# A transformer block followed by a recurrence: preparation reordered, tile 0's post stage reordered, work moved to GpSimd, clock products in two more tiles

## What was changed

- Preparation: the first six tiles (not four) are loaded and normalised first; statistics of the rest, the query's parts, the modulation and the steps of a pair stand at other places in each queue; key chunks 2 to 5 are taken by other pairs. The loads of the last two thirds of `w_ada` go to another queue.
- From pair 4 on GpSimd normalises the tiles, and from pair 3 on it squares the modulated rows (both were ScalarE's).
- Square roots: three Newton steps become one with fitted constants and one of third order, with two operations fewer.
- Tile 1's attention (beside tile 0's post stage) has tables of its own, and its query parts and tile 2's come earlier.
- `spare` adds products from slot 42 of tile 13 on, but not in slots with turns or feed-forward products.

```diff
-CHUNKS = {2: (0,), 3: (1,), 4: (2, 3), 5: (4,), 6: (5,), 7: (6,)}
-FIRST = 4
+CHUNKS = {2: (0,), 3: (1,), 4: (2,), 5: (3,), 6: (4, 5), 7: (6,)}
+FIRST = 6
@@ parts
-    if n + 3 >= 2 and live(n + 3):
+    if n + 3 >= 3 and live(n + 3):
         query(n + 3, t + LEAD)
-    if t >= TOK - LEAD + Q1[0] and live(n + 3):
+    if n == -2 and t >= TOK - LEAD:
+        for at in FIRST_QUERY.get(t + LEAD - TOK, ()):
+            query(2, at)
+        for at in STACK_1.get(t + LEAD - TOK, ()):
+            att(1, at)
+    if n == -1:
+        for at in STACK_2.get(t + LEAD, ()):
+            att(2, at)
+    if t >= TOK - LEAD + (Q1[0], UNIT_AT[0], 0)[max(0, -n)] and live(n + 3):
         att(n + 3, t + LEAD - TOK)
@@ tables
+TAIL = 42
+HEAVY = {Z_TURN, T2_TURN, *WO, *F1, *Y1_TURN, *F2, *O_TURN}
+FIRST_UNIT_AT = (4, 4, 4, 4, 5, 8, 12, 12, 18, 18, 18, 21, 21, 21, 21, 22, 22, 22, 24, 24, 24, 27, 29, 31, 32, 32, 32,
+                 32, 36, 37, 38, 40)
...
@@ spare
+    if n + (t >= TAIL) >= TILES - 2:
+        return [] if t + LEAD in HEAVY else [3, 3]
@@ gpsimd
+            def normal(m, e):
+                i = 2 * m + e
+                pool.wait_ge(s["t1_pe"], i - 1)
+                g.tensor_scalar(xn[:, e, :], x_all[:, i, :], alpha_all[:, i:i + 1], beta_all[:, i:i + 1],
+                                ALU.mult, ALU.add).then_inc(s["xn_g"], 1)
             def prepare(m, left):
+                if m > 1 and left == 2:
+                    for e in range(2):
+                        normal(m + 2, e)
+                if m > 1 and left:
+                    pool.wait_ge(s["t1T_a"], m + 2)
+                    pool.wait_ge(s["ss_pe"], m + 1)
+                    t1 = t1T[:, 2 * m + 2:2 * m + 4, :, :]
+                    g.tensor_tensor(t1sq[:], t1, t1, ALU.mult).then_inc(s["ss_g"], 1)
                 if left:
                     clips(m + 1)
+                if m == 1:
+                    logs_b(1, FIRST, TILES - FIRST)
...
-                if m == 0:
-                    query(0, Q_FACTOR)
-                    query(1, Q_FACTOR)
+                if m in (0, 2):
+                    query(m // 2, Q_FACTOR)
@@ scalar, prepare
-                if left:
-                    modulated(m + 1)
-                    norms(m + 1)
                 if m:
+                    if left:
+                        modulated(m + 1)
+                        if m == 1:
+                            norms(m + 1)
                     kev(m - 1, 1)
...
-                if left == 2:
-                    normal(m + 2, 0)
...
-                if left == 2:
-                    normal(m + 2, 1)
...
+                if m < 2:
+                    for e in range(2):
+                        normal(m + 2, e)
+                if m == PAIRS - 1:
+                    for at in Q1:
+                        att(1, at)
@@ vector, rsqrt (heads in the same way)
-                for _ in range(3):
-                    link(v.scalar_tensor_tensor(t_, y_, -0.5, y_, ALU.mult, ALU.mult))
-                    link(v.tensor_tensor(t_, t_, x_, ALU.mult))
-                    link(v.scalar_tensor_tensor(y_, t_, 1.5, y_, ALU.add, ALU.mult))
+                link(v.scalar_tensor_tensor(t_, y_, -FIRST_A, y_, ALU.mult, ALU.mult))
+                link(v.tensor_tensor(t_, t_, x_, ALU.mult))
+                link(v.scalar_tensor_tensor(y_, t_, FIRST_B, y_, ALU.add, ALU.mult))
+                link(v.scalar_tensor_tensor(t_, y_, CUBIC, y_, ALU.mult, ALU.mult))
+                link(v.tensor_tensor(t_, t_, x_, ALU.mult))
+                link(v.scalar_tensor_tensor(t_, t_, -1.25 / CUBIC, t_, ALU.add, ALU.mult))
+                link(v.scalar_tensor_tensor(y_, t_, 1.875, y_, ALU.add, ALU.mult))
```

More of the change, by code:

```diff
@@ L172, with by_slot @@
 EARLY_FILL = (25,)
-SCORE_UNITS = {at: [u for u, x in enumerate(UNIT_AT) if x == at] for at in UNIT_AT}
-EXPS = {at: [u for u, x in enumerate(EXP_AT) if x == at] for at in EXP_AT}
-OUTPUT_CHUNKS = {at: [k for k, x in enumerate(CHUNK_AT) if x == at] for at in CHUNK_AT}
+TAIL = 42
+HEAVY = {Z_TURN, T2_TURN, *WO, *F1, *Y1_TURN, *F2, *O_TURN}
+FIRST_UNIT_AT = (4, 4, 4, 4, 5, 8, 12, 12, 18, 18, 18, 21, 21, 21, 21, 22, 22, 22, 24, 24, 24, 27, 29, 31, 32, 32, 32,
+                 32, 36, 37, 38, 40)
+FIRST_EXP_AT = (10, 10, 10, 10, 10, 10, 12, 18, 20, 22, 22, 22, 24, 24, 24, 28, 28, 28, 28, 28, 29, 29, 29, 34, 34,
+                35, 35, 35, 37, 37, 37, 43)
+FIRST_CHUNK_AT = (10, 14, 15, 15, 15, 15, 16, 16, 16, 16, 16, 16, 16, 17, 21, 21, 22, 22, 22, 24, 24, 24, 24, 24, 24,
+                  24, 24, 24, 31, 31, 31, 31, 31, 31, 31, 32, 32, 32, 33, 33, 35, 35, 37, 37, 37, 37, 37, 37, 38, 38,
+                  38, 38, 38, 38, 38, 40, 45, 46, 48, 48, 49, 57, 57, 57)
+FIRST_QUERY = {0: (*Q_PE, Q_BIAS), 1: (Q_SQUARE,), 2: (Q_SUM,), 3: (Q_FACTOR,), 9: Q_SCALE}
+STACK_1 = {0: (QT[0],), 1: (QT[1],), 4: (QE[1], QE_V[1])}
+STACK_2 = {14: (Q1[0],), 15: (Q1[1],), 16: (QR,), 17: (Q2,), 18: (Q3,), 58: (QT[0],), 60: (QE[0], QE[1])}
+def by_slot(table):
+    return {at: [k for k, x in enumerate(table) if x == at] for at in table}
+SCORE_UNITS, FIRST_UNITS = by_slot(UNIT_AT), by_slot(FIRST_UNIT_AT)
+EXPS, FIRST_EXPS = by_slot(EXP_AT), by_slot(FIRST_EXP_AT)
+OUTPUT_CHUNKS, FIRST_CHUNKS = by_slot(CHUNK_AT), by_slot(FIRST_CHUNK_AT)
 def spare(n, t):
@@ L202 @@
 LOG_STEP = 0.5 * math.log(2.0) * 2.0 ** -23
-MAGIC = float(0x5F3759DF)
+MAGIC = float(0x5F1FFFF9)
+FIRST_A, FIRST_B = 0.703952253, 0.703952253 * 2.38924456
+CUBIC = math.sqrt(0.375)
 def build(nc, x, cond, w_q, b_q, w_k, b_k, w_v, b_v, w_o, b_o, w_f1, b_f1, w_f2, b_f2, w_ada, b_ada,
@@ L366, in _ @@
             sp.dma_start(wq[:], w_q.rearrange("(c p) n -> p c n", p=P)).then_inc(s["wq_in"], 16)
+            for c in range(DC):
+                sp.dma_start(wada[c][:, 2 * D:6 * D], w_ada[c * P:(c + 1) * P, 2 * D:6 * D]).then_inc(s["ada_in"], 16)
             for dst, w in ((wo, w_o), (wx, w_x)):
@@ L503, in prepare @@
                     pool.wait_ge(s["v_g"], 2 * m + e + 1)
-                if m == 0:
-                    query(0, Q_FACTOR)
-                    query(1, Q_FACTOR)
-            logs(0, 0, FIRST)
+                if m in (0, 2):
+                    query(m // 2, Q_FACTOR)
+            logs_a(0, 0, FIRST)
+            logs_b(0, 0, FIRST)
             restart()
             clips(0)
-            logs(1, FIRST, TILES - FIRST)
+            logs_a(1, FIRST, TILES - FIRST)
             restart()
@@ L631, in normal @@
             def normal(m, e):
-                if m == 2 and e == 0:
+                if m == FIRST // 2 and e == 0:
                     act.wait_ge(s["st_g"], 4)
@@ L701, in prepare @@
             def prepare(m, left):
-                if left:
-                    modulated(m + 1)
-                    norms(m + 1)
-                if m:
-                    kev(m - 1, 1)
+                if m:
+                    if left:
+                        modulated(m + 1)
+                        if m == 1:
+                            norms(m + 1)
+                    kev(m - 1, 1)
+                if m == 2:
+                    att(0, Q2)
+                ks = [(kc, u) for kc in CHUNKS.get(m, ()) for u in range(4)]
@@ new lines, in prepare @@
+                if m and left:
+                    sums(m + 1)
+                stacked(m, 0, 0)
+                stacked(m, 1, 0)
+                stacked(m, 0, 1)
+                stacked(m, 1, 1)
+                if m == 0:
+                    logs(1, FIRST, TILES - FIRST)
+                if m == 2:
+                    for at in QE:
+                        att(0, at)
+                if left:
+                    squares(m + 1, 0)
+                if m == 0:
+                    query(0, Q_SQUARE)
@@ L707, in prepare @@
+                if ks:
+                    first_exp(*ks[0])
+                if left:
+                    squares(m + 1, 1)
                 if m == 0:
                     query(1, Q_SQUARE)
-                stacked(m, 0, 0)
-                if left:
-                    sums(m + 1)
-                stacked(m, 1, 0)
-                stacked(m, 0, 1)
-                if left == 2:
-                    normal(m + 2, 0)
-                stacked(m, 1, 1)
-                if left == 2:
-                    normal(m + 2, 1)
@@ L719, in prepare @@
[L719 to L729, removed]
+                if ks:
+                    first_exp(*ks[1])
                 kev(m, 0)
@@ L731, in prepare @@
                 if m == 1:
-                    for at in QE:
+                    for at in Q1:
                         att(0, at)
+                if m < 2:
+                    for e in range(2):
+                        normal(m + 2, e)
+                if m == PAIRS - 1:
+                    for at in Q1:
+                        att(1, at)
                 for kc, u in ks[2:]:
@@ L746, in _ @@
             sums(0)
+            modulated(1)
             for e in range(2):
                 squares(0, e)
-            query(0, Q_SQUARE)
```

(158 more changed lines are left out.)

18 lines of the change are left out of this document (7 added, 11 removed).

## The program it belongs to

```python
ada = t_emb @ w_ada + b_ada
sh_msa, sc_msa, g_msa, sh_mlp, sc_mlp, g_mlp = split(ada, 6)
xn = layer_norm(logmap0(x)); xm = expmap0(xn * (1 + sc_msa) + sh_msa)
q, k, v = (_to_heads(plin(xm, w, b)) for w, b in ...)      # plin(x) = expmap0(logmap0(x) @ w + b)
attn = softmax(logmap0(q) @ logmap0(k).T / 4)
out_h = expmap0(attn @ logmap0(v))
x1 = mobius_add(x, expmap0(g_msa * logmap0(plin(_from_heads(out_h), w_o, b_o))))
xm = expmap0(layer_norm(logmap0(x1)) * (1 + sc_mlp) + sh_mlp)
ff = plin(plin(xm, w_f1, b_f1), w_f2, b_f2)
x = x + mobius_add(x1, expmap0(g_mlp * logmap0(ff)))       # layer 0
h_t = tanh(x_t @ Wx + b + h_{t-1} @ Wh);  out = x + h      # layer 1, 1024 steps in a row
```

## The kernel as it stood

| | |
|---|---|
| median of 3 runs | 1280.72 us (1279.97 to 1280.88) |
| the profiled execution | 1285.81 us, its span 1284.0 us |
| busy: PE / DVE / ACT / POOL | 88% / 48% / 52% / 31% of the span |
| chain of waits that ended last | PE 59%, DVE 18%, ACT 12%, issue 7%, POOL 2% |
| first step of the recurrence, last tanh | about 210 us, about 1280 us |

### Profiler output for the unedited kernel

One profiled execution on the slowest core, in us unless ns is written; L12 is line 12 of the kernel. 1 busy time (PEld: TensorE's weight loads), 2 busy tenths in 40 slices (PEclk: granted clock), 3 DMA queues, 4 the chain that ended last, 5 costly groups with the idle time before them and its releaser, 6 DMA issues.

```text
span 1284.0 us, 76830 instructions
## 1 busy us (share of the span) xinstructions
PE 1131.6 (88%) x35075; PEld 740.3 (58%) x35075; DVE 616.2 (48%) x2423; ACT 663.2 (52%) x2211; POOL 403.2 (31%) x1104
## 2 busy tenths in 40 slices
PE   6788788999999999999999999999999998977787
PEld 3455555666666666666656565656565656544333
DVE  4787324454545454545454444445454535343332
ACT  2688655555555555555555555555454545422211
POOL 4632143333232324242424242323232323122200
PEclk9899688999999999999999999999999999966999
DMA  7200000000000000000000000000000000000000
GB/s 186 83 1 3 6 3 11 5 17 5 10 11 10 11 10 11 10 11 10 11 10 11 8 13 7 15 7 14 5 17 5 16 5 17 4 8 9 5 9 6
DMA packets 16185, 19.77 MB, mean 15 GB/s; under 512 B 3570, under 2 KB 14962, under 8 KB 15860
## 3 DMA queue, kind: packets, MB, share of 16 engines
q1 hardware_dynamic: 13824, 12.59, 3.5%
q10 hardware_dynamic: 2036, 2.27, 0.7%
HBM read 10.66 MB, written 2.10 MB: 10 GB/s over the span
## 4 chain that ended last, share of the span: by engine, by line
PE 59%; DVE 18%; ACT 12%; issue 7%; POOL 2%; DVEq 0%; POOLq 0%; ACTq 0%
PE bank L1542 32%; DVE bank L1223 13%; ACT hist L871 9%; PE bank L1423 6%; PE bank L1454 6%; PE bank L1472 6%; PE bank L1294 2%; PE bank L1300 1%; PE bank L1558 1%; PE bank L1531 1%; PE bank L1325 1%; ACT qT L782 1%; PE bank L1306 1%; DVE work L1168 0%; POOL nq L427 0%
## 5 line engine op out<-in xcount | busy, mean ns | idle before, releaser
L1223 DVE STREAM_TRANSPOSE bank<-bank 128x64 f32<-128x64 f32 x1024 | 271.4, 265 | 563.9 <-PE bank L1542 559.9
L1542 PE MATMUL bank<-wh,hist 128*16 128x64 f32 x16384 | 441.1, 225 | 90.3 <-ACT hist L871 62.3
L871 ACT ACTIVATE hist<-bank 128x4 f32<-128x4 f32 x1024 | 178.3, 174 | 534.8 <-DVE bank L1223 533.7
L1542 PEld LDWEIGHTS bank<-wh,hist 128*16 128x16 f32 x16384 | 258.9, 97 | 325.9 <-ACT hist L871 299.1
L1472 PE MATMUL bank<-qT,kT 96*128 96x64 bf16 x3840 | 200.5, 196 | 14.8 <-ACT spare_buf L794 4.3
L794 ACT ACTIVATE xp_buf<-bank 128x512 f32<-128x512 f32 x320 | 189.3, 593 | 4.8 <-PE bank L1472 4.7
L1472 PEld LDWEIGHTS bank<-qT,kT 96*128 96x128 bf16 x3840 | 142.6, 99 | 76.5 <-ACT xp_buf L794 17.1
L1423 PE MATMUL bank<-wf,work 128*32 128x256 f32 x2048 | 161.6, 385 | 0.5 <-issue 0.5
L1454 PE MATMUL bank<-xp_buf,vals 128*17 128x64 f32 x5120 | 143.3, 222 | 2.7 <-issue 2.6
L427 POOL TENSOR_TENSOR scal<-scal,halves 128x1 f32<-128x1 f32 (+2 forms) x180 | 106.0, 589 | 100.9 <-ACT work L815 45.3
L1306 PE MATMUL bank<-ident_bf 128*128 128x128 bf16 (+3 forms) x543 | 126.8, 258 | 0.0
(11 more groups left out here) (227 smaller groups left out, 1306.3 us busy)
## 6 DMA issues: line engine op xcount, KB each, us to landing
wf<-in_L_cond_w_f_dram SPq DMA_DIRECT2D x2, 1024.0 KB, 6.2
work<-in_x_dram SPq DMA_DIRECT2D x32, 64.0 KB, 2.2
work<-work SPq DMA_DIRECT2D x16, 128.0 KB, 2.1
out_dram<-work SPq DMA_DIRECT2D x64, 32.0 KB, 1.6
xp_buf<-in_x_dram SPq DMA_DIRECT2D x2, 768.0 KB, 17.6
wf<-in_L_cond_w_ada_dram ACTq DMA_DIRECT2D x2, 512.0 KB
xp_buf<-in_x_dram SPq DMA_DIRECT2D x2, 256.0 KB, 4.1
wf<-in_L_cond_w_ada_dram ACTq DMA_DIRECT2D x2, 256.0 KB
```

Source lines behind the costliest of these rows:

```text
L871: a.activation(hist[:, :, ROWS * (t + 1):ROWS * (t + 1) + B], z[:, 64:128].rearrange("p (c r) -> p c r", c=2)[:, :, B * m:B * m + B], ACT. ...
L1223: v.transpose(z[:, 64:128], z[:, 0:64]).then_inc(s["tr_v"], 1)
L1542: mm = t_.matmul(z[32 * j:32 * j + ROWS, 0:64], hist[:, c, base:base + ROWS], wh[:, c, 64 * j:64 * j + 64], start=False, stop=(c == 1 and ...
```

## A guess before measuring

TensorE at full clock was taken to bound the steps from about 212 to 1120 us; preparation 13, post stage 9 and tail 8 sum to 30 us, hence 1251 us, between 1236 and 1268 us.

## On the chip

Run time went down by 0.66%.

The changed kernel takes 1272.10 us (median of 4 runs, 1270.41 to 1272.67), the kernel before 1280.35 us beside it; the ratio is 0.9934, with a 95% interval of 0.9917 to 0.9951. That is 8.3 us faster (1280.35 us less 1272.10), where 30 were forecast. The profiled execution took 1271.9 us, its span 1269.7 us. From trace to trace even the steps at full clock vary: from the first step to that of tile 13 the eight traces of this case, all at clock 1.00 there, took 859.4 to 866.5 us.

A forecast was written before the change was run, and what follows sets the result against it.

The forecast's parts named there:

- the preparation: Until about 145 us: pairs shortened from about 10.8 to 9.7 us, a query power and the loose end, together 13 us.
- tile 0's post stage: From 145 to 210 us: tile 1's attention matmuls fill gaps of the chain at the first and second gate, 9 us.
- the tail: About 1120 to 1190 us: products in tiles 13 and 14 hold the clock, ten steps in 10 us, not eight; 8 us.
- five pairs of tiles: In the preparation: ScalarE relieved, VectorE limits a pair to about 9.7 us instead of 10.8; five pairs give 5 us.
- a power of the query factors: In the preparation: one of the two 3.1 us powers of the query factors leaves the path, 3 us.
- the loose end: Preparation, 120 to 140 us, where waits bind: with tile 1's query parts done before the walk, 5 us.
- a gap of 13 us at the first gate: Post stage, 161.00 to 174.26 us: the chain's small GpSimd and VectorE operations, to be filled with tile 1's attention matmuls.
- The steps: About 212 to 1120 us, bound by TensorE at full clock: only two small VectorE operations a tile go, priced at zero.
- The way to the other side: GpSimd's slower squares and normalisations pace the pairs at some 14 us, products delay the steps: 1290 us; chance of slower 0.04.

## Review

### Why the prediction was wrong

The kernel became 8.3 us faster, where 30 were forecast: 13 for the preparation, 9 for tile 0's post stage, 8 for the tail. The main cause of the measured gain is the clock products in tiles 13 and 14. Put alone into the kernel before, they gave 0.9936 of its time, against 0.9934 for the whole change; the change without them gave 1.000 (0.9985 to 1.0015). So the tail came as forecast, and of the 22 us ahead of the first step nothing came that the time shows. Before, TensorE ran at half clock for most of 1127 to 1181 us, and eight steps fitted into 10 us; with the products it is ten. The Trainium skill, "TensorE: Matmul & The Clock Gate", in "Part 1: The HAM clock gate", says that "the default state is throttled, and activity releases the throttle". The traces agree: granted clock 0.50 between 1160 and 1170 us without the products, 1.00 with them.

**The tail, forecast 8 us: right.** 8.65 us in the first two traces, 8.3 us by the run with these products alone (1279.57 less 1271.31).

**The preparation, forecast 13 us: the step that failed.** The forecast added 5 us for five pairs of tiles, 3 for a power of the query factors and 5 for the loose end; none of the three came. For the pairs it read ScalarE's 19.08 busy of 20 us as what paces them, and took VectorE's 9.7 us as the pace once ScalarE was relieved. ScalarE was relieved (16.69 of 20 us), and a pair at full clock took 11.0 us instead of 10.8, which was the shortest of four distances before (10.8 to 14.1 us). A pair is paced by a loop through the engines: rows modulated, squared, summed, projected, then either scaled on VectorE and copied on ScalarE or held up in TensorE's queue, then exponentials and the next rows modulated. The squares are part of it wherever they run, and on GpSimd they took 1.04 us against 0.63 on ScalarE. With the squares alone put back on ScalarE a pair at full clock took 10.6 us, with squares and normalisation put back 10.73, with ScalarE busy 19.50 of 20 us. The Trainium skill, "GPSIMD Engine Reference", in "4.1 Engine selection", puts two-input elementwise work on VectorE, as GpSimd takes about twice as long. No run here put the squares on VectorE; against ScalarE the factor was 1.65 (1.04 over 0.63).

The loop does not account for the whole preparation. With both put back on ScalarE it ended at 137.6 us, and in a second kernel with the same preparation at 135.9; with both on GpSimd it ended at 145.2, 148.8 and 148.3 us (the changed kernel, the one without the tail's products, the one with the normalisation factors earlier), and with the code of before at 142.7 and 143.0. So the reordering without the move won 5 to 7 us, and the kernels with the move ended 7.6 to 12.9 us later than those without it. Of the 7.6 us, 0.6 lie in two pairs at full clock and 4.8 in two pairs in which the clock was at its lower level for part of the time. With the squares alone put back the preparation still ended at 143.6 us, again with two longer pairs (14.4 and 13.0 us) at mean clocks of 0.88 and 0.74. That the later end goes with more half clock is shown (a mean of 0.87 to 0.92 over these preparations, 0.95 and 0.96 with both put back); that the move to GpSimd brings the half clock on is likely, not shown.

The 3 us for the query's power did not come either. The power did leave the chain, and the second half of the normalisation factors (14 small GpSimd operations for ten tiles, 58 to 64 us) came to stand there. Moving these earlier won nothing (0.9942 against 0.9934), because the projection and ScalarE's queue behind it end at the same time. The loose end, from the last pair's rows to the end of the preparation, took 27.7 us before and 28.7 after, with tile 1's query parts now inside it.

**The post stage of tile 0, forecast 9 us: too large.** The forecast was that the attention's products fill a gap of 13 us at the first gate, where the chain of waits runs through small GpSimd and VectorE operations, and a like gap at the second. The stage went from 67.4 to 61.7 us, 5.7 us. In the chain the first gap fell from 13 to 4.5 us, but TensorE had been busy 9.66 of its 13.26 us: there was less room than the sum took. From the projection's result to the second gate the stage won 1.3 us (36.7 to 35.4), ahead of that result, where 157 of TensorE's products are left of 270, 4.6 us (18.3 to 13.7). The second gap was not filled: from the second gate to the first step it is 12.4 us before and 12.6 after. How the 4.6 us divide between the attention's products and tile 1's query parts, which now stand in the preparation, is open.

The sum also left out the clock. In the changed kernel's post stage it averaged 0.84, which is 61.7 x (1 - 0.84) x 2, some 20 us at half clock. When the preparation was shortened by putting the moved work back on ScalarE, this stage ran at 0.73 and grew to 66.2 us, so that 7.6 us won became 3.2. With products beside tile 1's score units the clock was 0.90, the stage took 60.4 us, the first step came at 196.3 us, and the kernel took 0.9863 of the time before (0.9840 to 0.9886).

**The steps, priced at zero: right as far as it can be seen.** From the first step to that of tile 13 the two traces have 866.1 and 863.7 us, but the same stretch took 859.4 to 866.5 us over eight traces at full clock; and as the change without the tail's products took 1.000 of the time before, no gain remains for the steps.

**Sum.** A preparation some 2 to 6 us longer and a post stage 4 to 7 us shorter about cancel: the first step came at 210.1 and 208.7 us in two traces with the code of before there, at 206.9, 209.5 and 209.0 us in three with the change. The way to the other side that the prediction named, GpSimd setting the pace of the pairs at 14 us, did not come: GpSimd was busy 11.32 of 20 us, and a pair at full clock took 11.0 us. It was right only in that the move costs. The forecast's range rested on two terms, preparation and post stage, that were added as if each gain would reach the first step.

What stays open: by time alone the kernel with squares and normalisation back on ScalarE (0.9908, 0.9884 to 0.9933) and the changed one (0.9934, 0.9917 to 0.9951) overlap in their intervals. That the squares cost some 0.4 us a pair on GpSimd is shown by the traces; that the whole move costs 3 us of the kernel's time is likely, not settled.

### What to carry to other kernels

An engine that is busy 95% of a stage is not thereby what paces it: follow the loop from one round to the next, and move work off an engine only if its share of that loop gets shorter on the other one. Compare rounds only at the same granted clock. A gap in the chain of waits is not idle time of the engine that is to fill it: read that engine's busy time inside the gap first. Where TensorE waits between short bursts, read the granted clock of the stretch first, since a stage that gets shorter elsewhere can lose it again to half clock, and products that nothing reads can hold it. Test the smallest part of a large change by itself; here two lines in `spare` were the whole gain.

### What the runs showed of the hardware

The same code ahead of the first step, in the changed kernel with and without the tail's products, ended its preparation at 145.2 and 148.8 us, at mean granted clocks of 0.92 and 0.87: where a stage waits often, the clock and with it the stage's end can differ by some microseconds from one execution to the next. Half clock is not the only such difference: the steps up to tile 13 took 863.7 us in the one and 859.4 in the other, both at clock 1.00; what makes that difference is open. And adding TensorE work shortened TensorE's busy time: with squares and normalisation on ScalarE, 32 more products in the post stage took it from 56.02 to 50.47 us, as the stage then ran at a mean clock of 0.90 instead of 0.73.
